# Edge lists of a four-layer graph network: the list by source built by scatters and one-hot matmuls, three other lists scattered in other stages

## Chip, cores, metric

One core of one Trainium2 chip. The metric is the device time of the whole program in microseconds (us); the profile adds the span of one execution of it.

## What is computed

The input is 3,125 nodes with 256 features, 50,000 edges (`src`, `dst`, sorted by `dst`) and 64 attributes for each edge. Eight blocks follow each other, each added to `x` after a LayerNorm; four of them walk over edges:

```python
x = x + L0_gnn(ln(x))   # attention, 4 heads: e = exp(-leaky(s[src] + d[dst])); sums of e*h[dst] by src
x = x + L0_ffn(ln(x))   # 6 experts, top 2
x = x + L1_gnn(ln(x))   # attention, 2 heads, sums by src
x = x + L1_ffn(ln(x))   # 8 experts, top 2, tokens sorted by expert
x = x + L2_gnn(ln(x))   # two layers, softmax over the edges of each dst
x = x + L2_ffn(ln(x))   # half of the tokens
x = x + L3_gnn(ln(x))   # messages x_j[dst] * (edge_attr @ G.T), sums by src
x = x + L3_ffn(ln(x))   # router: softmax over 32,768 other edges, then 4 experts
```

## The kernel before

The program is a row of stages. Each has its own buffers and semaphores, and an all-engine barrier stands ahead of its block; nothing of a stage starts before all engines have left the one before. The names in the profile's tiles begin with a letter of the stage's tag. In order: `set`, `os`, `od`, `or` (edge lists), `t0`, `e0`, `f0` (first attention), `k1`, `c1`, `m1` (first experts), `t2`, `e2`, `f2`, `k3`, `c3`, `pt3`, `st3`, `m3`, `tr3`, `od_read`, twice `t4`, `e4`, `f4`, then `k5`, `p5`, `m5`, `t6`, `e6`, `r6`, `o6`, `or_read`, `t7`, `e7`, `s7`, `c7`, `k7`, `m7`, `out`.

An edge pass (`edge_pass`, `edge_filter`) wants its edges grouped by tile of 128 nodes, padded to whole columns of 128 slots. `place_edges` makes such an order: VectorE counts the edges of each of 25 tiles (line 303), TensorE sums the counts, VectorE then ranks each edge (lines 320 to 328, 25 rounds of an equality, a scan and a predicated copy over 391 columns) and writes for each edge the row of a DRAM table to which its record goes (line 338). There are 391 columns of 128 edges for `src` and `dst`, 256 for the router. ScalarE's queue fills the table with padding records by 20 DMAs (line 278).

The records get there by `Scatter` (line 177): GpSimd issues one indirect DMA for each column of 128 edges, and at the end of its share waits until all have landed. It is run inside other stages as a job. Before the change:

- by source (`src_table`, records of 66 words: other end, local index, 64 attributes): 10 columns in `os` itself, 76 in `od`, 67 in `or`, 238 in `t0`. `e0` reads the first two words back (line 742) and unpacks them (lines 1055, 1056) ahead of its gathers.
- by destination (`dst_table`, 2 words): 36 columns in `f0`, 26 in `k1`, 6 in `c1`, 323 in `m1`.
- router (`router_table`, 2 words): 256 columns in `m3`.

`make_table` (`t0`, `t2`, `t4`, `t7`) normalizes the nodes (lines 423 to 440), multiplies them (lines 612 to 619) and stores the table of rows (line 504) from which the pass gathers (line 755). `send_tokens` (`st3`) scatters the tokens to their expert's rows with 50 indirect DMAs (line 1736). `pick_tokens` (`p5`) ranks scores on VectorE and has nothing on GpSimd after its first two instructions. `feed_forward` (`m1`, `m5`, `m7`) and `expert_groups` (`m3`) are matmuls.

```python
for n, c in enumerate(range(self.start, self.end)):
    b = (n // SB) % self.BATCHES
    if n % SB == 0 and sent[b]:
        pool.wait_ge(self.scattered[b], 16 * sent[b])
```

Of the kernel before, what the change touches and what calls it, by code (L numbers as in the profile page):

```python
# [42 lines left out]
BIG = 1e30  # L43

# [75 lines left out]
def setup(nc, k, x):  # L120

    with stage(nc, "set") as st:
        iota_i = st.sb("iota_i", [P, P], I32)
        zeroed, cast, made, loaded = (st.sem(s) for s in ("zeroed", "cast", "made", "loaded"))
# [27 lines left out]
        @block.sync  # L152
        def _(sp):
            full = (NT - 1) * P
            sp.dma_start(k.X[:, 0:NT - 1, :], x[0:full, :].rearrange("(t p) d -> p t d", p=P)).then_inc(loaded, 16)
            sp.wait_ge(zeroed, 1 + 6)
            sp.dma_start(k.X[0:REST, NT - 1, :], x[full:N, :]).then_inc(loaded, 16)
            sp.wait_ge(loaded, 1 + 32)

# [26 lines left out]
def place_edges(nc, k, tag, seg, oth, attr, table, row, rec, tile_of, hot, edges, size=SLOTS, jobs=(), own=0, begins=None):  # L186
# [8 lines left out]
    with stage(nc, tag) as st:  # L195
# [44 lines left out]
        attr_in = st.sem("attr_in")  # L240
        scatters = [Scatter(st, f"job{n}", *job) for n, job in enumerate(jobs)]
        first = Scatter(st, "first", row, rec, table, edges, 0, own) if own else None
# [3 lines left out]
        def _(pool):  # L246
# [5 lines left out]
            pool.memset(fill[:, :, 0:1], N).then_inc(fill_made, 1)  # L252
            pool.memset(fill[:, :, 1:2].bitcast(F32), -1.0).then_inc(fill_made, 1)
            for scatter in scatters:
                scatter.run(pool)
            if own:
                pool.wait_ge(filled, 1 + 16 * U * G)
                if attr is not None:
                    pool.wait_ge(attr_in, 1 + 64)
                pool.wait_ge(noted, 1 + 3)  # L260
                first.run(pool)

        @block.sync
        def _(sp):
            sp.dma_start(seg_i[:], seg).then_inc(loaded, 16)
            sp.dma_start(oth_i[:], oth).then_inc(loaded, 16)
            if attr is not None:
                for q in range(4):
                    part = slice(q * m // 4, (q + 1) * m // 4)
                    sp.dma_start(rec[:, part, :], attr[:, part, :]).then_inc(attr_in, 16)  # L270
                sp.wait_ge(attr_in, 1 + 64)

        @block.scalar
        def _(act):
            act.wait_ge(fill_made, 1 + 3)
# [3 lines left out]
            act.wait_ge(filled, 1 + 16 * U * G)  # L279

        @block.vector
        def _(dve):
# [18 lines left out]
            with dve.Fori(0, NT) as b:  # L301
                dve.wait_ge(counted, 1 + b)
                dve.tensor_scalar(hit[:, 0, :], tile_f[:], k.iota[0:pb, ds(b, 1)], 0.0, ALU.is_equal, ALU.add,
                                  accum_out=count[:, ds(b, 1)]).then_inc(counted, 1)
# [12 lines left out]
            def place(b, h, first):  # L317
                if not first:
                    dve.wait_ge(placed, 1 + b - 1)
                dve.tensor_scalar(hit[:, h, :], tile_f[:], k.iota[0:pb, ds(b, 1)], None, ALU.is_equal)\  # L320
                   .then_inc(hits, 1)
                dve.wait_ge(hits, 1 + b + 1)
                dve.tensor_tensor_scan(rank[:, h, :], ones_m[:], hit[:, h, :], start[0:pb, ds(b, 1)],
# [6 lines left out]
            place(0, 0, True)  # L330
            with dve.Fori(0, (NT - 1) // 2) as i:
                place(i * 2 + 1, 1, False)
                place(i * 2 + 2, 0, False)
# [6 lines left out]
            if attr is not None:  # L340
                dve.wait_ge(attr_in, 1 + 64)
            dve.tensor_scalar(rec[:, :, 0:1], oth_i[:].unsqueeze(2), 0, None, ALU.add).then_inc(noted, 1)
# [109 lines left out]
def make_table(nc, k, tag, w, a_far, a_near, table, near, acc=None, bias=None, guard=False, softmax=None,  # L452
# [12 lines left out]
    with stage(nc, tag) as st:  # L465
# [25 lines left out]
        def _(sp):  # L491
# [13 lines left out]
            for u in range(TG):  # L505
                sp.wait_ge(stored[u], 1 + 16 * NTG)
# [146 lines left out]
def edge_pass(nc, k, tag, table, other, local, tile_of, hot, near, acc, softmax=None, guard=False, slots=None):  # L653
# [12 lines left out]
    with stage(nc, tag) as st:  # L666
# [231 lines left out]
        def _(dve):  # L898
# [159 lines left out]
            if slots is not None:  # L1058
                note(0)
# [1778 lines left out]
```

## Time and profile before

| what | us |
|---|---|
| median of 3 runs (lowest, highest) | 6984.27 (6964.17, 6997.22) |
| the profiled execution, its own time | 6980.93 |
| its span | 6978.8 |
| busy: TensorE, VectorE, GpSimd, ScalarE | 5017.2, 3775.8, 3544.4, 2785.8 |
| `set`, `os`, `od`, `or`, `t0`, until `e0` begins | 0 to about 639.8 |

How it is read: because of the barriers the time is a sum over stages. The windows view gives each stage's length and what each engine was busy with in it; the timeline of one engine gives where a stage begins and ends on that engine. Engines are PE (TensorE), DVE (VectorE), ACT (ScalarE), POOL (GpSimd), SP (the queue that issues DMAs). Busy time of GpSimd in a scatter is the time in which it makes the DMA, and not that of the transfer.

### The profile page before, as it was taken

How to read it: one execution, taken by the hardware profiler on the slowest of the kernel's cores; microseconds unless marked ns; L12 is line 12 of the kernel's file. 1: busy time of each engine (PE TensorE's matmuls, PEld its weight loads, DVE VectorE, ACT ScalarE, POOL GpSimd, SP SyncE). 2: the span in 40 equal slices, each digit the busy share in tenths (PEclk: the TensorE clock that was granted, in tenths of full speed). 3: DMA queues.
4: the chain of work that ended last, by engine and by line, in shares of the span. 5: the costliest groups of instructions: out<-in, count | busy, mean ns of one | idle time of the engine just before them, and what ended most of it. 6: DMA issues, size and time to landing. Idle time of an engine off the chain costs nothing. (4 is left out here: it accounts for less than half of the span.)

```text
span 6978.8 us, 96161 instructions
## 1 busy us (share of the span) xinstructions
PE 5017.2 (72%) x22029; PEld 3752.3 (54%) x22029; DVE 3775.8 (54%) x14208; ACT 2785.8 (40%) x8564; POOL 3544.4 (51%) x3634
## 2 busy tenths in 40 slices
PE   0011887499778826993898588835779988799798
PEld 0011666366566615772666466624446655699576
DVE  6611776433366640113888588764347753699622
ACT  0001655422244411221787487711321124699421
POOL 3676776577277617702777277700037740477100
PEclk9965987699888758997999799958879997555699
DMA  5113444000134414552444344500025430001000
GB/s 192 30 46 41 106 106 90 15 10 10 41 106 106 91 66 155 176 176 85 105 106 104 63 105 106 100 14 13 11 79 132 131 76 2 8 8 8 18 12 18
DMA packets 400197, 500.67 MB, mean 72 GB/s; under 512 B 213760, under 2 KB 308155, under 8 KB 398620
## 3 DMA queue, kind: packets, MB, share of 16 engines
q0 software_dynamic: 150976, 312.71, 19.1%
q1 hardware_dynamic: 240156, 168.36, 8.4%
q10 hardware_dynamic: 8640, 14.97, 0.6%
q8 instruction: 139, 2.28, 0.1%
q14 instruction: 286, 2.34, 0.1%
HBM read 423.65 MB, written 72.12 MB: 71 GB/s over the span
## 5 line engine op out<-in xcount | busy, mean ns | idle before, releaser
L850 PE MATMUL e_psO<-e_ROWS,e_S 128*128 128x257 f32 (+3 forms) x4080 | 1267.6, 439 | 4.5 <-DVE e_ROWS L932 4.1
L755 POOL DMA_INDIRECT e_ROWS<-table,src_other x840 | 820.9, 977 | 394.2 <-issue 236.7
L755 POOL DMA_INDIRECT e_ROWS<-table,dst_other x880 | 846.1, 961 | 282.6 <-issue 225.4
L850 PEld LDWEIGHTS e_psO<-e_ROWS,e_S 128*128 128x128 f32 x4080 | 829.2, 236 | 77.1 <-DVE e_ROWS L932 7.1
L807 ACT ACTIVATE e_VAL<-e_S,e_FAR 128x128 f32<-128x128 f32 x2160 | 696.2, 390 | 237.6 <-DVE e_FAR L1009 220.8
L2240 POOL DMA_INDIRECT e_ROWS<-table,src_other x420 | 399.1, 950 | 629.8 <-POOLq L80 502.1
L881 PE MATMUL e_psS<-ident,e_S 128*128 128x128 f32 x2040 | 509.9, 339 | 214.7 <-DVE e_S L1021 213.6
L1532 PE MATMUL m_psA<-XT,m_W 128*128 x1440 | 407.5, 440 | 195.4 <-DMA m_W<-in_fw 132.1
L765 ACT ACTIVATE e_ST<-e_psS 128x256 f32<-128x256 f32 x1020 | 387.7, 380 | 392.7 <-PE e_psS L881 390.4
L881 PEld LDWEIGHTS e_psS<-ident,e_S 128*128 128x128 f32 x2040 | 281.2, 168 | 449.4 <-DVE e_S L1021 402.3
L865 PEld LDWEIGHTS e_psZ<-e_NB,e_ST 128*128 128x128 f32 x2400 | 393.7, 234 | 207.3 <-issue 203.1
L1595 DVE SCALAR_TENSOR_TENSOR X<-m_psB,gates,X 128x256 f32 x275 | 133.1, 484 | 681.1 <-PE m_psB L1556 666.7
L177 POOL DMA_INDIRECT src_table<-src_rec,src_row x391 | 382.1, 977 | 214.1 <-issue 118.0
L177 POOL DMA_INDIRECT dst_table<-dst_rec,dst_row x391 | 389.6, 997 | 179.6 <-issue 117.7
L865 PE MATMUL e_psZ<-e_NB,e_ST 128*128 128x2 f32 (+1 forms) x2400 | 423.7, 283 | 76.8 <-DVE e_NB L996 73.6
L1532 PEld LDWEIGHTS m_psA<-XT,m_W 128*128 128x128 f32 x1440 | 272.3, 192 | 326.7 <-issue 221.0
L796 ACT ACTIVATE e_ROWS<-e_ROWS 128x64 f32<-128x64 f32 (+1 forms) x1260 | 369.3, 356 | 171.1 <-DVE e_ROWS L940 164.3
L905 DVE TENSOR_TENSOR acc<-e_psO,acc 128x260 f32 (+1 forms) x840 | 356.8, 425 | 140.6 <-PE e_psO L850 79.4
L755 POOL DMA_INDIRECT e_ROWS<-table,r_other x320 | 355.7, 1111 | 150.7 <-issue 116.6
L873 PE MATMUL e_psV<-ident,e_VAL 128*128 128x128 f32 x1520 | 359.8, 350 | 61.5 <-ACT e_VAL L807 56.1
L788 ACT ACTIVATE e_ROWS<-e_ROWS 128x256 f32<-128x256 f32 x880 | 399.5, 501 | 0.1
L1572 ACT ACTIVATE m_H<-m_psA,m_B 128x640 f32<-128x640 f32 x180 | 142.5, 793 | 506.2 <-PE m_psA L1532 484.1
(459 smaller groups left out, 10003.1 us busy)
## 6 DMA issues: line engine op xcount, KB each, us to landing
m_W<-in_mW SPq DMA_DIRECT2D x64, 1024.0 KB, 5.5
e_ROWS<-table,src_other POOLq DMA_INDIRECT x1260, 2.8
e_ROWS<-table,dst_other POOLq DMA_INDIRECT x880, 2.8
src_table<-os_fill ACTq DMA_DIRECT2D x20, 693.0 KB
e_FE<-src_table SPq DMA_DIRECT2D x210, 64.0 KB
src_rec<-in_attr SPq DMA_DIRECT2D x3, 3234.0 KB
rows<-pt_zeros SPq DMA_DIRECT2D x4, 2048.0 KB, 13.1
m_XR<-rows SPq DMA_DIRECT2D x32, 256.0 KB
```

Source lines behind the costliest of these rows:

```text
L177: pool.indirect_dma_start(out=self.table, out_offset=bass.IndirectOffsetOnAxis(ap=self.row[0:here, c:c + 1], axis=0), in_=self.rec[0:here, ...
L755: pool.indirect_dma_start(out=ROWS[:, v, i, :], out_offset=None, in_=table, in_offset=bass.IndirectOffsetOnAxis(ap=other[:, c:c + 1], axis ...
L765: act.activation(ST[:, v, :, :], psS[:, v % 2, 0:G * P].rearrange("p (i n) -> p i n", n=P), ACT.Copy)\
L788: ins = act.activation(ROWS[:, v, i, 0:hd], ROWS[:, v, i, 0:hd], ACT.Copy, scale=ROWS[:, v, i, hd:tw])
L796: ins = act.activation(ROWS[:, v, 1, part], ROWS[:, v, 1, part], ACT.Copy, scale=ROWS[:, v, 1, h * f1 + hd:(h + 1) * f1])
L807: ins = act.activation(VAL[:, v, i, h, :], S[:, v, i, :], ACT.Copy, scale=FAR[:, v, i, h:h + 1])
L850: ins = pe.matmul(psO[:, v % 2, i % each, 0:tw], S[:, v, i, :], ROWS[:, v, i, :], start=(shared or i == 0), stop=(shared or i == G - 1))
L865: ins = pe.matmul(zeta(v)[:, i, :], ST[:, v, i, :], rhs, start=True, stop=True)
L873: ins = pe.transpose(psV[:, v % 2, n * P:(n + 1) * P], VAL[:, v, i, h, :], k.ident[:])
L881: ins = pe.transpose(psS[:, v % 2, i * P:(i + 1) * P], S[:, v, i, :], k.ident[:])
L1532: ins = pe.matmul(psA[:, n % 2, half, 0:HALF], w[:, i, c * P:(c + 1) * P], src(i, half), start=(i == 0), stop=(i == ks - 1))
L2240: pool.indirect_dma_start(out=ROWS[:, v, i, :], out_offset=None, in_=table, in_offset=bass.IndirectOffsetOnAxis(ap=other[:, c:c + 1], axis ...
```

## The change

The list by source no longer takes its attributes along. Each edge becomes one number, `256 * other + local + 1`, called its code. `os` computes the codes, the target partition and the target column of each edge, and scatters nothing. The codes then reach their slots in two ways. For columns 0 to 171 (`Spread`) VectorE makes two matrices for a column of 128 edges, `pick` (128x128, one-hot of the partition) and `put` (128x420, the code at the target column), and TensorE multiplies them and adds all 172 columns up in one PSUM bank: 75 columns in `or`, 97 in `t0`. For columns 172 to 390 (`Scatter`, records of one word into `src_words`) GpSimd scatters, 88 in `or` and 131 in `t0`. At the end of `t0` SP reads `src_words` back, and VectorE adds the bank, sets the padding and unpacks both numbers; `e0` has neither read nor unpacking.

What else moves:

- `x` is loaded in `os` and not in `set`.
- The attributes are scattered on their own (`StreamScatter`), 36 columns in `f0`, 26 in `k1`, 6 in `c1`, 323 in `m1`. They are no longer held in SBUF: GpSimd's queue loads them in pieces of 16 columns (512 KB) into three buffers, the next piece ahead of the scatters of this one. There are 3, 2, 1 and 21 pieces.
- `od` stands where `st3` stood, and the 50 DMAs of `st3` are its job (`Send`); its four small VectorE instructions go into `pt3`.
- The 391 columns by destination are scattered in `m3`; the 256 of the router in `k5` (38), `p5` (96) and `m5` (122).
- The loops of `place_edges` and `make_table` are written out; `e6` reads its attributes as whole rows of 64 words.

```diff
@@ class Spread (new)
+    BUFFERS = 6
...
+    def dve(self, dve, columns):
+        for n in range(self.dve_at, min(self.dve_at + columns, self.count)):
+            b, c = n % self.BUFFERS, self.start + n
+            if n >= self.BUFFERS:
+                dve.wait_ge(self.spread, 1 + n - self.BUFFERS + 1)
+                dve.nop(nofuse=True)
+            dve.tensor_scalar(self.pick[:, b, :], self.k.iota[:], self.codes.part[:, c:c + 1], None, ALU.is_equal)
+            dve.tensor_scalar(self.put[:, b, :], self.codes.iota, self.codes.col[:, c:c + 1],
+                              self.codes.code[:, c:c + 1], ALU.is_equal, ALU.mult).then_inc(self.put_made, 1)
+            self.dve_at = n + 1
+    def pe(self, pe, columns):
...
+            pe.wait_ge(self.put_made, 1 + n + 1)
+            pe.matmul(self.out, self.pick[:, b, :], self.put[:, b, :], start=self.opens and n == 0,
+                      stop=self.closes and n == self.count - 1).then_inc(self.spread, 1)
@@ class StreamScatter (new)
+    BUFFERS = 3
+    PIECE = 16
...
+                pool.dma_start(self.rec[b][:, 0:end - c, :], self.records[:, c:end, :]).then_inc(self.piece_in[b], 16)
+        load(0)
+        for n, (first, end) in enumerate(self.pieces):
+            b = n % self.BUFFERS
+            load(n + 1)
+            pool.wait_ge(self.piece_in[b], 16 * (n // self.BUFFERS + 1))
+            for c in range(first, end):
...
@@ place_edges
-            with dve.Fori(0, NT) as b:
+            for b in range(NT):
...
+                if spread:
+                    spread.dve(dve, 1)
...
+            for b in range(NT):
+                place(b, b % 2)
+                if spread:
+                    spread.dve(dve, 2)
...
+                then(dve.scalar_tensor_tensor(out=codes.code, in0=codes.code, scalar=float(CODE), in1=loc[:],
+                                              op0=ALU.mult, op1=ALU.add))
@@ make_table
-            with pe.Fori(0, NTG) as it:
+            for it in range(NTG):
...
+                    if spread:
+                        spread.pe(pe, 3)
+            if spread:
+                spread.pe(pe, spread.count)
...
+            if slots is not None:
+                sp.wait_ge(sent, 1 + 1)
+                sp.dma_start(back[:], slots.words.rearrange("(p c) w -> p (c w)", p=P)).then_inc(back_in, 16)
...
+                dve.tensor_tensor(back_f[:], back_f[:], spread.out, ALU.add).then_inc(read, 1)
...
@@ edge_pass
-                if slots is not None and g in (0, U):
-                    pool.wait_ge(noted, 1 + (2 if g == 0 else 2 * len(pieces)))
@@ edge_filter
-                sp.dma_start(FE[:, v, :, :], by_part[:, ds(g * G, G), 2:2 + nf]).then_inc(attr_in[v], 16)
+                sp.dma_start(FE[:, v, :, :], by_part[:, ds(g * G, G), :]).then_inc(attr_in[v], 16)
@@ program
-                cuts = [10, 86, 153, m]
+                cuts = [0, 3 * NT, 3 * NT + IN_TABLE, 3 * NT + IN_TABLE + IN_ROUTER, m]
...
-            d_cuts = [0, 36, 62, 68, m]
+            s_cuts = [0, 36, 62, 68, m]
...
-                place_tokens(nc, k, "pt3", gates[:], slot[:], weight[:], expert_of[:], rows3)
-                send_tokens(nc, "st3", XR[:], slot[:], weight[:], rows3)
+                place_tokens(nc, k, "pt3", gates[:], slot[:], weight[:], to[:], expert_of[:], rows3)
+                place_edges(nc, k, "od", a["dst"], a["src"], dst_table, dst_row[:], dst_rec[:], by_dst[2][:],
+                            by_dst[3][:], edges, jobs=[(Send, XR[:], to[:], rows3)], begins=dst_begins[:])
...
+            r_cuts = [0, 38, 134, rm]
```

## Rows read from the trace of the kernel before

**Rows 1.** Windows, all engines, by stage: length, busy (instructions), granted clock, DMA share, GB/s.
```profile
...
124.00:235.00 111.00, 3.51 (x9) 1.70 (x9) 74.88 (x156) 0.00 (x0) 78.24 (x81) 1.00 0.11 31
235.00:331.00 96.00, 3.12 (x9) 1.70 (x9) 59.70 (x158) 0.43 (x1) 65.06 (x72) 1.00 0.11 30
331.00:640.00 309.00, 32.91 (x152) 24.25 (x153) 43.43 (x144) 21.34 (x81) 229.88 (x238) 0.59 0.12 39
...
1353.00:1805.00 452.00, 406.15 (x1560) 291.29 (x1560) 145.35 (x300) 94.96 (x120) 310.33 (x323) 0.99 0.10 13
2585.00:2659.00 74.00, 0.00 (x0) 0.00 (x0) 0.76 (x4) 0.00 (x0) 48.46 (x52) 0.50 0.25 89
2659.00:3177.00 518.00, 472.31 (x2176) 397.83 (x2176) 59.02 (x128) 122.38 (x257) 244.83 (x256) 0.99 0.54 171
4586.00:4646.00 60.00, 35.24 (x150) 29.77 (x150) 32.23 (x135) 17.39 (x56) 0.00 (x0) 0.50 0.00 0
4646.00:4770.00 124.00, 0.00 (x0) 0.00 (x0) 97.69 (x153) 0.00 (x0) 0.52 (x2) 0.50 0.05 13
4770.00:4965.00 195.00, 176.60 (x720) 136.90 (x720) 24.22 (x50) 38.13 (x45) 0.00 (x0) 0.97 0.04 12
```

**Rows 2.** Windows of the scatters of line 177 alone, by stage.
```profile
...
124.00:226.00 102.00, 77.70 (x76) 1.00 0.12 33
...
331.00:634.00 303.00, 229.88 (x238) 0.59 0.12 39
1213.00:1273.00 60.00, 48.42 (x36) 0.50 0.02 1
...
1354.00:1764.00 410.00, 310.33 (x323) 0.99 0.11 14
```

**Rows 3.** Timeline of GpSimd where stages meet: start, length, instruction, idle before.
```profile
...
123.90 0.32 POOL L247 IOTA od_g_i<- 25x230 int32 x1 [4.52 <-POOLq L80]
...
224.36 0.95 POOL L177 DMA_INDIRECT src_table<-src_rec,src_row  x1 [0.30 <-issue]
235.48 0.26 POOL L247 IOTA or_g_i<- 25x170 int32 x1 [10.17 <-POOLq L80]
...
632.46 0.92 POOL L177 DMA_INDIRECT src_table<-src_rec,src_row  x1 [0.30 <-issue]
644.38 7.04 POOL L755 DMA_INDIRECT e_ROWS<-table,src_other  x1 [11.00 <-DVE src_local L1056]
...
682.46 0.94 POOL L755 DMA_INDIRECT e_ROWS<-table,src_other  x1 [7.28 <-DVE src_local L1056]
```

**Rows 4.** Timeline of VectorE, its last instructions in os, od, or.
```profile
...
109.13 0.64 DVE L354 TENSOR_SCALAR src_hot<-os_psum,os_t_f 25x420 f32<-25x420 f32 x1
...
217.18 0.39 DVE L363 COPY dst_begins<-od_psum 128x220 f32<-128x220 f32 x1 [1.25 <-PE od_psum L376]
...
312.77 0.32 DVE L363 COPY r_begins<-or_psum 128x160 f32<-128x160 f32 x1 [1.05 <-PE or_psum L376]
```

**Rows 5.** Groups by form, VectorE, 0 to 640 us: busy, mean ns, idle before.
```profile
...
L320 DVE TENSOR_SCALAR os_hit<-os_tile_f,iota 128x391 f32<-128x391 f32 x25 | 10.5, 418 | 0.0
...
L440 DVE TENSOR_SCALAR t_XN<-X,t_n_mv,t_n_rs 128x256 f32 x20 | 7.2, 424 | 0.1
...
L351 DVE TENSOR_SCALAR os_past<-os_g_f,os_end_c 25x420 f32<-25x420 f32 x1 | 0.4, 426 | 0.0
```

**Rows 6.** Groups, TensorE, 640 to 660 us, granted clock 0.5.
```profile
...
L840 PE MATMUL e_psO<-src_hot,e_ROWS_T 25*128 25x420 f32 x8 | 6.0, 922 | 0.8 <-ACT e_ROWS_T L824 0.8
```

**Rows 7.** Groups, TensorE, 1354 to 1800 us, granted clock 0.99.
```profile
...
L1532 PE MATMUL m_psA<-m_H,m_WM 128*128 128x320 f32 x480 | 133.1, 435 | 8.2 <-PE m_psA L1532 7.0 <-ACT m_H L1572 1.2
```

**Rows 8.** Timeline: the ends of f0 and m1 on VectorE, start of m1 on GpSimd.
```profile
...
1282.65 1.49 DVE L1145 TENSOR_TENSOR X<-X,f_h 128x1280 f32<-128x1280 f32 x1
...
1354.35 0.96 POOL L177 DMA_INDIRECT dst_table<-dst_rec,dst_row  x1 [4.24 <-POOLq L80]
...
1802.37 0.48 DVE L1595 SCALAR_TENSOR_TENSOR X<-m_psB,gates,X 128x256 f32 x1
```

More of the change, by code:

```diff
@@ L190, in place_edges @@
+def place_edges(nc, k, tag, seg, oth, table, row, rec, tile_of, hot, edges, size=SLOTS, jobs=(), begins=None,
+                codes=None, words=None, spread=None, x=None):
     pb, m = seg.shape
@@ L239, in place_edges @@
         filled = st.sem("filled")
-        attr_in = st.sem("attr_in")
-        scatters = [Scatter(st, f"job{n}", *job) for n, job in enumerate(jobs)]
-        first = Scatter(st, "first", row, rec, table, edges, 0, own) if own else None
+        x_in, coded = st.sem("x_in"), st.sem("coded")
+        spread = spread and Spread(st, k, *spread)
+        scatters = [kind(st, f"job{n}", *job) for n, (kind, *job) in enumerate(jobs)]
         block = st.block()
@@ L486, in make_table @@
         pad_stored = st.sem("pad_stored")
-        scatters = [Scatter(st, f"job{n}", *job) for n, job in enumerate(jobs)]
+        spread = spread and Spread(st, k, *spread)
+        if slots is not None:
+            back = st.sb("back", [P, slots.other.shape[1]], I32)
+            back_f = st.sb("back_f", [P, slots.other.shape[1]])
+            pads = st.sb("pads", [P, slots.other.shape[1]])
+            sent, back_in, read = st.sem("sent"), st.sem("back_in"), st.sem("read")
+        scatters = [kind(st, f"job{n}", *job) for n, (kind, *job) in enumerate(jobs)]
         block = st.block()
@@ L1095, in finish_attention @@
         divided, steps, exps = st.sem("divided"), st.sem("steps"), st.sem("exps")
[L1096 removed]
+        scatters = [kind(st, f"job{n}", *job) for n, (kind, *job) in enumerate(jobs)]
         block = st.block()
@@ L1244, in tokens @@
         loads = (0 if w is None else 2) + (0 if hidden is None else 2)
-        scatters = [Scatter(st, f"job{n}", *job) for n, job in enumerate(jobs)]
+        scatters = [kind(st, f"job{n}", *job) for n, (kind, *job) in enumerate(jobs)]
         block = st.block()
@@ L1391, in choose @@
         at_diff = []
-        scatters = [Scatter(st, f"job{n}", *job) for n, job in enumerate(jobs)]
+        scatters = [kind(st, f"job{n}", *job) for n, (kind, *job) in enumerate(jobs)]
         block = st.block()
@@ L1488, in feed_forward @@
         n_rest = 4 if mid is not None else 2
-        scatters = [Scatter(st, f"job{n}", *job) for n, job in enumerate(jobs)]
+        scatters = [kind(st, f"job{n}", *job) for n, (kind, *job) in enumerate(jobs)]
         block = st.block()
@@ L1774, in expert_groups @@
         made, out_made = st.sem("made"), st.sem("out_made")
-        scatters = [Scatter(st, f"job{n}", *job) for n, job in enumerate(jobs)]
+        scatters = [kind(st, f"job{n}", *job) for n, (kind, *job) in enumerate(jobs)]
         block = st.block()
@@ L2006, in pick_tokens @@
         order, lows, moved, counted = (st.sem(s) for s in ("order", "lows", "moved", "counted"))
+        scatters = [kind(st, f"job{n}", *job) for n, (kind, *job) in enumerate(jobs)]
         block = st.block()
@@ L2015, in _ @@
                                pattern=[[-1, P]], channel_multiplier=1).then_inc(lows, 1)
+            for scatter in scatters:
+                scatter.run(pool)
         @block.sync
```

338 lines of the change are left out of this document (190 added, 148 removed).

## The prediction, made before the changed kernel ran

> **What bounds the kernel now.** The windows by stage come first [rows 1]. The program is a row of stages behind barriers, so no single engine bounds it: each stage has its own. `od`, `or` and `t0` take 111, 96 and 309 us. In `t0` GpSimd is busy for 230 of 309 us and everything else for at most 43: it does nothing but scatter. The windows of line 177 alone give the price of a scatter [rows 2]: 238 in 303 us of `t0` and 323 in 410 us of `m1` are 1.27 us each (about 0.96 us of making plus 0.30 us to the next), 76 in 102 us of `od` about 1.32, and 36 in 60 us of `f0` 1.6. So the front is 391 scatters in a line. The timeline of GpSimd at the seams [rows 3] shows what lies between: GpSimd idles 4.5 us from `os` to `od` and 10.2 us from `od` to `or`, and `e0` starts its first gather 11.0 us after the last scatter. `m1` (452 us), `m3` (518) and `p5` (124) are bounded by other engines [rows 1]; what GpSimd does there is hidden as long as it ends first.
>
> **`set` and `os`.** The load of `x` leaves `set`. It was waited for at the seam to `os`, and a seam that GpSimd sets is 4.5 us at the least [rows 3]: I take -2 us, an estimate with bounds 0 and -4.5. In `os` VectorE is done at 109.8 [rows 4] and GpSimd's 10 scatters run to 119.4, the next stage starting at 123.9 [rows 3]. The scatters go; seven instructions over 391 columns come and two go. The nearest row, an equality over 391 columns, is 0.42 us [rows 5], so +2 us. The load of the attributes leaves too; VectorE's chain never waited for it. VectorE then ends at 109.8 - 2 + 2, a seam of 3 us follows: `or` starts at 112.8.
>
> **`od` leaves the front.** From 123.9 to 235.5 [rows 3]: -111.6 us.
>
> **`or`.** Before, VectorE took from 235.5 to 313.1 [rows 3, 4], 77.6 us. It gains 75 columns. `pick` is an equality over 128 columns against one per-partition scalar, below the 0.42 us of the same over 391. `put` is 420 columns with two such scalars: 0.43 us if it runs as the one-scalar form over 420 [rows 5], 0.58 if the two-scalar form of `t_XN` (0.42 for 256) grows by 1 ns a column. Back to back, the five `t_XN` of a group start 0.35 us apart, so each hides some 0.07 of its length. A column costs then 0.45 us at best, 0.67 at worst, plus a wait and a nop of up to 0.2. I take 0.73: 55 us, bounds 34 and 65. VectorE: 77.6 + 55 = 132. GpSimd: 88 scatters of 1.27 are 112, under it. TensorE: a product of 420 columns is two records; at clock 0.5 eight records take 6.0 us, 1.5 us a product [rows 6], at full clock 320 columns take 133.1/480 = 0.28 us a record, so 0.73 us a product [rows 7]. 75 of them are 55 to 112 us and run behind VectorE. Stage plus seam 135, so `t0` starts at 248.
>
> **`t0`.** GpSimd: 131 x 1.27 = 166 us. VectorE: its own 43 us [rows 1] with some 12 of waits, plus 97 x 0.73 = 71, 126. TensorE: 33 us busy [rows 1] plus 97 x 0.73 = 104, or 179 at 1.5 us. GpSimd bounds. But VectorE now works beside it all the time, and that has a price: `od` scatters at 1.32 against 1.27 with 25 equalities over 391 columns beside 76 scatters, 4.6 us or 0.18 for each; for a 128-column `pick` 0.12, so 12 us for 97. `put`, if it is of the two-scalar kind whose 256 columns take as long as 391 of the other, adds none. Stage: 0.7 + 166 + 12 = 179, then 2 us until the last has landed, 0.4 + 3 for the read-back, 5 for seven dependent instructions over 420 columns, 3 for the seam: 192. `e0` begins at 440 and not at 639.8: **-200 us**.
>
> The Trainium skill, page "SBUF — State Buffer", section "Who interferes with whom", speaks against this: `tensor_scalar` between SBUF operands may take the port pair that VectorE shares with GpSimd, and then "the other fully blocks". Read strictly, each new instruction stops GpSimd for its whole length, 0.28 + 0.43 us a column, which is the second rival below; by the rows of `od` it is under half of that.
>
> **`e0`.** Its first gather came 4.6 us into the stage, then the second 7.3 us later than it could, for the unpacking [rows 3]. Both waits are gone; the memset of the sums (the gather of 7.04 us) stays. -9 us, bounds -4 and -12, since a later gather can wait on sums anyway.
>
> **`od` in the place of `st3`.** `st3` took 74 us with VectorE idle [rows 1]. `od`'s VectorE needs from 123.9 to 217.6, 93.7 us [rows 3, 4], 50 scatters (63 us) lie beside it, seam 3: 97. **+23 us**. The four moved instructions hide under the stage's own DMA of zeros.
>
> **`m3`.** 391 x 1.263 = 494 of 518 us: hidden, cover 20 us. **`k5`, `m5`:** 38 x 1.27 = 48 under 60, 122 x 1.27 = 155 under 195 [rows 1]: 0. **`p5`:** 96 x 1.27 = 122 plus landing and seam 5, against 124 [rows 1], VectorE busy beside it: +4, bounds 0 and +12.
>
> **`StreamScatter`.** No row shows a direct DMA on GpSimd's queue. The nearest is the indirect one of as many descriptors (128 partitions), 0.96 + 0.30. Above: one descriptor for each 256 B row would be 16 times that, 15.4 us. I take 1.3, as a piece is contiguous on each partition. Each job also waits once, about 3 us, for its first piece. `f0`: GpSimd's 36 end at 1272 against 1284.1 of VectorE [rows 2, 8], 7 us more leave it inside but near the seam: +1. `k1`: hidden. `c1`: GpSimd ended last, 4.2 us ahead of `m1` [rows 8]: +5. `m1`: 409 + 3 + 21 x 1.3 = 439 from its start against 448 of VectorE [rows 8], landing and seam behind: +2, bounds 0 and +12; above 1.6 us a piece it stops being free, 21 us for each further one.
>
> The Trainium skill's "DMA: Bandwidth & Descriptors", section "Anatomy of one DMA", puts such a transfer at about 2.0 us plus its bytes at 436 GB/s, an estimate of 3.2 us for a piece; it is latency, which the piece loaded ahead hides, and changes only the first wait.
>
> **Written-out loops.** Four more `make_table` of 5 rounds: -3 us, bounds 0 and -8; in `t0` the rounds were limited by copies, not by branches.
>
> **Sum.** -200 - 9 + 23 + 4 + 1 + 5 + 2 - 3 = -177. The profiled execution took 6980.9, so 6804; it lies 3.3 under the median of the runs, so 6807 in their terms.
>
> **Rivals.**
> 1. As above, 6790 to 6825: 0.47.
> 2. Cheap columns and no interference: 0.45 us a column makes `or` 112 and not 132 us, `t0` loses the 12, `m1` and `p5` the 6. 6770. For it: waits between dependent instructions (0.2 us each) may be filled by the new ones. 0.20.
> 3. TensorE stays at clock 0.5 (1.2 GHz), where `t0` was for much of its time [rows 1]. `t0` needs about 12 until its first product, 33 + 17 for its own products, slower, and 97 x 1.5, together 207 before the read-back and not 179: +28, 6835. 0.15.
> 4. Full lock: `or`'s GpSimd 112 + 53 = 165 against 132, `t0` +56: 6896. For it the skill's rule, and `f0`'s 1.6 us a scatter beside instructions of 1.49; against it the 0.18 us of `od`. 0.10.
> 5. The other side: GpSimd writes a descriptor for each row of 256 B. At 15.4 us a piece `m1` becomes 3 + 409 + 323 = 735 us, +286; `f0`, `k1` and `c1` add some 75: about 7160. It decides from about 8 us a piece on, where the 27 pieces, less their cover, eat the 177. 0.04.
> 6. The spread doesn't relieve the front (products wait for `put` and `put` for products in turn, a round trip each): two columns a round cost 3 us more, `or` and `t0` +90: 6900. 0.04.
>
> The range reaches from rival 2 to rival 3 with the bounds of the smaller terms, 6765 to 6865. Half a per cent, about 35 us, is what a measurement of this kernel tells from no change: faster 0.94, same 0.02, slower 0.04.
>
> **What would show it.** `e0` begins at 440 (420 to 475). In `or` VectorE ends last, at 130 us from its start; in `t0` GpSimd's last scatter stands 170 to 185 us after its first and the read-back ends 10 us later. 88 and 131 scatters above 1.4 us each say rival 4. The product's two records 0.75 us apart say clock 0.5. `od` takes 97 us, `m1` and `m3` keep 452 and 518, `c1` gains 5, `p5` at most 12. A POOL record of several us for a piece says rival 5. I am wrong first if GpSimd's rate beside VectorE is not `od`'s.

## The result, and the profile after

The changed kernel takes 6874.87 us (median of 4 runs, 6868.08 to 6890.14) against 6978.51 (6964.17 to 6997.22) for the kernel before: a ratio of 0.9853, 95% interval 0.9822 to 0.9884. It is 104 us faster; 177 were predicted. The profiled executions took 6880.4 and 6980.9, with spans of 6878.6 and 6978.8.

Since the program is a row of stages, the 100.2 us between the two spans can be given out exactly. The table measures each part from VectorE's first instruction in it to its first one in the next; the last column is what the prediction had for it.

| part | before | after | difference | predicted |
|---|---|---|---|---|
| start until `e0` | 643.2 | 415.0 | -228.2 | -200 |
| `e0` | 569.7 | 557.0 | -12.7 | -9 |
| `f0`, `k1`, `c1`, `m1` | 593.0 | 599.2 | +6.2 | +8 |
| `t2` | 75.8 | 83.5 | +7.7 | up to -3 |
| `e2` to `c3` | 678.1 | 678.1 | 0 | 0 |
| `pt3` and `st3`, then `pt3` and `od` | 103.5 | 124.2 | +20.7 | +23 |
| `m3` | 516.9 | 616.8 | **+99.9** | 0 |
| `tr3` to `k5` | 1466.1 | 1462.4 | -3.7 | 0 |
| `p5` | 128.3 | 138.7 | +10.4 | +4 |
| `m5` to the end | 2204.4 | 2203.9 | -0.5 | 0 |
| sum | | | -100.2 | -177 |

So the front gave more than was promised, and one stage that was booked at nothing took 100 us away. The windows of the changed kernel, in the order and with the columns of [rows 1] (`or`, `t0`, `m1`, `t2`, `od`, `m3`, `p5`, `m5`):

```profile
102.00:236.00 134.00, 69.76 (x159) 28.32 (x159) 101.53 (x306) 0.00 (x0) 95.50 (x93) 0.90 0.04 5
236.00:413.00 177.00, 103.25 (x344) 61.91 (x344) 108.45 (x346) 22.04 (x81) 127.62 (x131) 0.81 0.09 24
1122.00:1570.00 448.00, 406.62 (x1560) 291.49 (x1560) 145.36 (x300) 95.31 (x120) 326.46 (x342) 0.99 0.18 57
1570.00:1653.00 83.00, 60.34 (x200) 34.49 (x200) 25.11 (x99) 21.93 (x81) 0.00 (x0) 0.75 0.16 48
2365.00:2456.00 91.00, 3.79 (x11) 1.97 (x12) 73.04 (x156) 0.00 (x0) 52.79 (x51) 0.50 0.25 76
2456.00:3074.00 618.00, 499.64 (x2176) 418.15 (x2175) 59.29 (x129) 122.62 (x257) 373.19 (x390) 0.92 0.57 143
4536.00:4670.00 134.00, 0.00 (x0) 0.00 (x0) 97.74 (x153) 0.00 (x0) 93.82 (x98) 0.50 0.07 13
4670.00:4867.00 197.00, 176.68 (x720) 136.91 (x720) 25.20 (x53) 39.16 (x46) 118.39 (x122) 0.97 0.05 12
```

Read `m3` against its row in [rows 1]: the same 2,176 matmuls, GpSimd busy for 373 of 618 us and so not the bound, but the DMA share went up (0.54 to 0.57) while the rate went down (171 to 143 GB/s). Transfers take longer and carry less. How that looks for a single transfer is in the DMA view of 300 us in the middle of `m3`, first before, then after (queue 1 is the one that brings the weights; then transfers of a kind, KB each, and the median us from issue to landing):

```profile
q1 hardware_dynamic: 43745, 52.69, 53.5%
...
m_W<-in_mW SPq DMA_DIRECT2D x38, 1024.0 KB, 5.5
results<-m_Y SPq DMA_DIRECT2D x19, 256.0 KB, 2.2
```

```profile
q1 hardware_dynamic: 34197, 41.26, 56.4%
...
m_W<-in_mW SPq DMA_DIRECT2D x28, 1024.0 KB, 10.5
...
results<-m_Y SPq DMA_DIRECT2D x15, 256.0 KB, 7.0
```

The block of weights lands after 10.5 us and not 5.5, the results after 7.0 and not 2.2, and 28 blocks come in where 38 did. TensorE waits for them: the waits of the stage (us in total, times, longest), before and then after, show it idle for the small table that is queued behind the weights.

```profile
PE m_psT L1882 <- DMA m_AF<-in_affine: 5.8, 2, 4.7
```

```profile
PE m_psT L1964 <- DMA m_AF<-in_affine: 96.0, 20, 8.7
```

That is 90 us more of waiting, most of the loss. Some of the rest is that the same matmuls keep TensorE busy for 499.6 us and not 472.3: its mean granted clock is 0.92 in this stage and was 0.99. While scatters run, a group's results leave 15.5 to 25 us after those of the group before; behind the last scatter, at 2944, they come every 15.5 to 16 us again. So it is the scatters that run now, or their number: 391 and not 256.

The end of `or` is the other place to look at. GpSimd's and VectorE's timelines:

```profile
223.40 0.96 POOL L172 DMA_INDIRECT src_words<-src_word,src_row  x1 [0.31 <-issue]
237.02 0.96 POOL L172 DMA_INDIRECT src_words<-src_word,src_row  x1 [12.67 <-POOLq L83]
```

```profile
213.69 0.32 DVE L445 COPY r_begins<-or_psum 128x160 f32<-128x160 f32 x1 [1.05 <-PE or_psum L462]
236.48 0.28 DVE L612 MEMSET t_zeros<- 128x260 f32 x1 [22.46 <-PEq L83]
```

VectorE is done at 214.0, GpSimd's last scatter at 224.4, and `t0` begins 12 us later. The stage took the 135 us that were predicted, but by the other engine.

### The profile page after: what moved, and what is told of

The parts are those of the page before. It is cut to its first block and busy times, and to the rows that moved or that the text cites. A ratio compares the mean times of both kernels' runs of the same rounds, so it can differ in the third digit from the quotient of the medians.

```text
span 6878.6 us, 95652 instructions
## 1 busy us (share of the span) xinstructions
PE 5189.3 (75%) x22373; PEld 3835.9 (56%) x22373; DVE 3880.8 (56%) x14558; ACT 2789.8 (41%) x8564; POOL 3802.8 (55%) x3879
## 5 line engine op out<-in xcount | busy, mean ns | idle before, releaser
L172 POOL DMA_INDIRECT dst_table<-dst_rec,dst_row x391 | 374.6, 958 | 141.9 <-issue 118.9
L212 POOL DMA_INDIRECT src_table<-m_job_rec,src_row x323 | 315.5, 977 | 103.2 <-issue 98.1
```

The costliest lines, as they stand in the source:

```text
L172: pool.indirect_dma_start(out=self.table, out_offset=bass.IndirectOffsetOnAxis(ap=self.row[0:here, c:c + 1], axis=0), in_=self.rec[0:here, ...
```

## The experiments

Fourteen kernels, and the changed one a second time (x17). Where nothing else is said, an edit is made to the changed kernel, a time is that of one run, and "m3" is measured as in the table above (616.8 us for the changed kernel, 516.9 before; some expectations say 619.7 and 518.3, which are the same stages from barrier to barrier).

### Is it the scatters, and is it their number?

```diff
-                          ..., jobs=[(Scatter, dst_row[:], dst_rec[:], dst_table, edges, 0, m)])
+                          ..., jobs=[])
```

> m3 runs without any scatter beside it; the records of the list by destination are left out, so its time alone is read. The stage took 518.3 us with the router's 256 scatters (before) and 619.7 us with the 391 by destination (after). Theory A (the scatters by destination hold up the other transfers): m3 comes back to 505 to 520 us, the landing of m_W to under 6 us and that of the results to about 2 us. Theory B (m3 became slower for another reason: memory placed elsewhere, the tables at other addresses, the clock of TensorE): m3 stays at 590 to 620 us. The whole by A is 100 us under the changed kernel, about 6775, by B about 6875.

```diff
-                          ..., jobs=[(Scatter, dst_row[:], dst_rec[:], dst_table, edges, 0, m)])
+                          ..., jobs=[(Scatter, r_row[:], r_rec[:], rtable, r_edges, 0, rm),
+                                     (Scatter, r_row[:], r_rec[:], rtable, r_edges, 0, m - rm)])
```

> m3 scatters the router's 256 columns and then its first 135 again, 391 scatters in all, and the list by destination is left out. It keeps the number and takes the other addresses. Theory A1 (number: 135 scatters more cost the 101 us, the period of a group is stretched for as long as scatters run): m3 590 to 620 us. Theory A2 (addresses: only the scatters by destination stall the queues): m3 at 515 to 530 us and landings of m_W at 5.6 us all through. If both have a share, 550 to 580.

Without scatters m3 takes 516.2 us, with 391 of the router's 517.3. Theory A holds in the form A2: the number costs nothing, as the prediction had it (391 scatters under a cover of 20 us); where they write does. B is out. The times of the whole, 7115.7 and 7114.3, are of no use and missed the 6775: with the list left out all its slots are padding, and the two passes `e4` take 753 and 751 us and not 586 and 583 (the last section comes back to it).

### Which property of the list by destination?

```diff
+class Strided(Scatter):
+    STEP = 100
+    def order(self):
+        n = self.end - self.start
+        return [self.start + i * self.STEP % n for i in range(n)]
...
-                          ..., jobs=[(Scatter, dst_row[:], dst_rec[:], dst_table, edges, 0, m)])
+                          ..., jobs=[(Strided, dst_row[:], dst_rec[:], dst_table, edges, 0, m)])
```

> The same 391 scatters by destination with the same rows and records, but the columns are taken in steps of 100 and not one after the other; nothing else moves. The edges stand sorted by destination, so column c goes to 128 rows that lie one table column (8 B) behind those of column c - 1. Theory A2a (successive scatters write into the same few lines of memory and wait for each other): apart by 100 columns they don't share, m3 falls to 515 to 540 us, landings of m_W to about 6 us. Theory A2b (it is the pattern inside one scatter, 128 rows at one fixed distance): that is kept, m3 stays at 600 to 620 us.

```diff
-                place_edges(nc, k, "od", a["dst"], a["src"], ...
+                place_edges(nc, k, "od", a["dst_dealt"], a["src_dealt"], ...
...
+    def dealt(x, pad):
+        out = np.full((P, m), pad, x.dtype)
+        full = e // P * P
+        out[:, :m - 1] = x[:full].reshape(P, m - 1)
+        out[:e - full, m - 1] = x[full:]
+        return out
```

> The list by destination gets its edges dealt in another way: partition p holds 390 consecutive edges, so a column takes 128 edges from far-apart places, and both patterns (inside a scatter and from one to the next) are broken up. The computation is complete. Theories A2a and A2b both expect m3 at 515 to 540 us and the whole 80 to 100 us under the changed kernel, 6775 to 6800, ratio to the kernel before 0.971 to 0.975. A1 and B expect no change: 6875, ratio 0.985. od keeps its 91 us, its work doesn't depend on the order.

Steps of 100 give 534.8 us for m3 and 6798.7 for the whole. That is what theory A2a had (successive scatters share memory), and it reads like its confirmation; the layouts below refute it. Dealt edges give 515.8, and 6783.57 for the whole (5 runs, 6776.06 to 6787.50), ratio 0.9711, interval 0.9697 to 0.9724. So the order in which the same edges are scattered is worth 91 us. Its 300 us of `m3` are those of the kernel before again:

```profile
q1 hardware_dynamic: 43519, 52.57, 53.3%
...
m_W<-in_mW SPq DMA_DIRECT2D x38, 1024.0 KB, 5.7
results<-m_Y SPq DMA_DIRECT2D x19, 256.0 KB, 2.2
```

What I had written on the pattern for x3 was wrong, though. A slot's number is the tile's first slot, plus the edges of lower partitions in the same tile, plus the rank in its own partition; its row in the table is `(slot mod 128) * 440 + slot / 128`. A tile of some 2,000 edges sorted by destination fills 15.6 columns, so each partition holds about 16 of them, and partition p of one column goes to slot 16p and a bit. Partitions p, p + 8, p + 16 and so on, whose slots lie 128 apart, then meet in one partition of the table, in neighbouring table columns, 8 B apart. The sharing lies inside a scatter. Worked out with this rule for 50,000 sorted random destinations: the 128 records of one scatter go into about 52 stretches of 64 B (0.40 per record), those of 16 scatters in a row into about 0.2 per record. The unsorted router and source lists have about 1 per record for one scatter, and so have dealt edges.

```diff
-    STEP = 100
+    STEP = 8
```

> As x3_column_order (m3 534.8 us), with steps of 8 columns and not 100: a scatter writes 64 B behind the one before it, where columns one after the other write 8 B behind (m3 619.7). If what successive scatters share is a stretch of memory of up to 64 B, m3 takes 530 to 540 us as with 100. If it is a larger one, some of it comes back, m3 560 to 620.

> As x3_column_order with steps of 16 columns, which is one tile: a scatter and the next write for different tiles, and what is shared between scatters is gone (0.41 of a 64 B stretch per record for one scatter and for 16). Steps of 8 (558.5 us) share some (0.42 for one, 0.33 for 16), steps of 1 most (0.40 and 0.22). Theory L expects about what 100 gave, 530 to 540 us. If the distance in the table counts, it lies between 8 and 100, 540 to 560.

558.5 and 549.1 us, both between 616.8 and 534.8. With steps of 16 the next scatter writes for another tile, so nothing is left of the sharing between scatters, and `m3` still takes 33 us more than with dealt edges. How the time hangs on the step is not shown by these: `m3` of one and the same code varies by more than the steps differ. In two kernels that change nothing in `m3` (x6 and x9) it took 589.0 and 591.9 us, in the changed kernel and its second run (x17) 616.8 and 619.6. The windows of x6 and x17:

```profile
2456.17:3045.21 589.04, 489.60 (x2172) 410.69 (x2172) 59.01 (x129) 122.64 (x257) 372.00 (x390) 0.94 0.56 150
```

```profile
2459.19:3078.81 619.62, 499.43 (x2172) 418.60 (x2172) 59.00 (x128) 122.51 (x257) 371.71 (x389) 0.91 0.56 143
```

What sets the 31 us between them is open; x6 and x9 ran on one chip and x17 on another. Between kernels with this sharing, only larger differences are read below.

To tell sharing inside a scatter from sharing between scatters, the table's layout was changed:

```diff
-            dve.scalar_tensor_tensor(out=row, in0=part_i[:], scalar=float(c_all), in1=col_i[:],
+            major, by, minor = (col_i, P, part_i) if tag == "od" else (part_i, c_all, col_i)
+            dve.scalar_tensor_tensor(out=row, in0=major[:], scalar=float(by), in1=minor[:],
```

> Only m3 is to be read. The list by destination is written at its slot number and not at partition times 440 plus column, and nothing reads it back in that order, so the list's order in the later stages is left out. Worked out from the slot rule: in the changed kernel the 128 records of a scatter lie in 0.4 x 128 different stretches of 64 B, those of 16 scatters in a row in 0.22 of a stretch per record, spread over the whole table. Here each record of one scatter has a stretch of its own, but 16 in a row have 0.20 per record, and one scatter's writes lie within 16 KB. Theory L (scatters running at once wait for each other where they write into one 64 B stretch): m3 stays at 590 to 620 us. Theory W (only records of one scatter in one stretch cost): m3 at 515 to 530.

> As x12_rows_by_slot, with the edges dealt as in x4_dealt_edges; again only m3 is to be read and the list's order later is left out. One scatter's writes lie over the whole table, no two in one 64 B stretch, and 16 in a row have 0.18 of a stretch per record: shared between scatters alone. Theory L: m3 at 590 to 620 us, as x12. Theory K (it is the concentration of the writes in a small part of the table, not the stretch they share): m3 at 515 to 530 here, and 590 or more in x12. Theory W: 515 to 530 in both.

517.4 and 517.2 us. Sixteen scatters in a row write into each other's 64 B stretches as much as in the changed kernel (0.20 and 0.18), within 16 KB in one case and over the whole table in the other, and nothing slows down. Theories L and K are out. In x12 the records of one scatter lie 16 slots, 128 B, apart: by the same rule two of them share each stretch of 256 B and four each of 512 B, and that costs nothing either. Then the reverse, more of it inside one scatter, in another layout:

```diff
-            then(dve.tensor_scalar(part_i[:], slot_i[:], P - 1, None, ALU.bitwise_and))
-            then(dve.tensor_scalar(col_i[:], slot_i[:], 7, None, ALU.arith_shift_right))
+            strips, shift, apart = (16, 4, 8 * c_all) if tag == "od" else (P, 7, c_all)
+            then(dve.tensor_scalar(part_i[:], slot_i[:], strips - 1, None, ALU.bitwise_and))
+            then(dve.tensor_scalar(col_i[:], slot_i[:], shift, None, ALU.arith_shift_right))
```

(with `apart` in the place of `c_all` in the row)

> Only m3 is to be read; the list's order in the later stages is left out. The record of a slot is written at (slot mod 16) times 3520 plus slot over 16, so the 128 records of a scatter mostly stand side by side, 8 B apart, and go into 0.32 x 128 stretches of 64 B (the changed kernel: 0.40), while the address pattern as a whole is another. The scatter's edges are in the order of the changed kernel. Theory W (records of one scatter in one 64 B stretch, written at the same time, hold up each other and the other transfers): m3 at 590 us or more. If it is the particular pattern of the changed kernel, strips of 128 B at 3520 B distance, and not the sharing: 517 us as in x12 and x13.

> x15_shared_within with the columns in steps of 100. Each scatter has the same sharing inside (0.35 of a stretch per record), scatters in a row share nothing more. In the changed kernel's pattern steps of 100 brought m3 from 619.7 to 534.8, although the sharing inside stayed. Theory W alone expects no difference to x15 here. If sharing inside costs most where the next scatters write into the same stretches too, m3 falls here to 530 to 550 and x15 stands at 590 or more.

> The changed kernel once more, for how far m3 and t2 vary between executions: m3 took 619.7 us in its profile and 589.0 and 591.9 in two kernels whose m3 is the same, t2 84 in most and 76 in two (one a loop, one written out). Expected: m3 between 589 and 620, t2 either 76 or 84.

In `m3`, x15 takes 635.8 us, x16 690.3, x17 619.6. Side by side, the windows of `m3` with rows by slot (x12) and with records side by side in one scatter (x15):

```profile
2457.76:2975.15 517.39, 471.71 (x2172) 397.48 (x2172) 59.00 (x128) 122.64 (x257) 372.98 (x391) 0.99 0.53 171
```

```profile
2450.96:3086.81 635.85, 501.12 (x2172) 419.70 (x2172) 59.00 (x128) 122.64 (x257) 371.09 (x389) 0.92 0.56 139
```

Theory W has passed both ways: every kernel whose scatters write several records into one 64 B stretch within one scatter has m3 above 534 us, every other has 515.8 to 517.4. GpSimd's busy time is 371 to 374 us in all of them: the issuing of a scatter shows nothing of it. What it doesn't explain is the size of the cost. Steps of 100 relieve the layout of the changed kernel (616.8 to 534.8) and burden that of x15 (635.8 to 690.3, where one of the expectations had no difference and the other a fall to 530 to 550). The two layouts also differ in which records meet, in the changed kernel those of partitions 8 apart, in x15 those of neighbours; no run takes this by itself. All that stays open. So does the length of the stretch: 64 B is my choice for counting and not a measured size, and x12 shows only that it is under 256 B.

### Does the spread hold up GpSimd in `or`?

```diff
-                    return codes, summed, cuts[n], cuts[n + 1], n == 0, n == 1
+                    return codes, summed, cuts[n], cuts[n + 1], n == 1, n == 1
...
-                            r_hot[:], r_edges, jobs=[by_pool(2)], begins=r_begins[:], spread=by_pe(0))
+                            r_hot[:], r_edges, jobs=[by_pool(2)], begins=r_begins[:])
```

> The changed kernel, where or gives no column to the matmuls: VectorE doesn't build the 75 pairs, GpSimd's 88 scatters stay. Those 75 columns of the list by source are left out of the sum. Theory C (VectorE's pick and put hold up GpSimd's scatters): 88 scatters fall from 1.386 us each to 1.27, 112 us in all and not 121.6, VectorE ends near 78 us, and or takes 122 to 124 us and not 134.5. Theory D (in or something else makes a scatter longer, the other work of the stage): they stay at 1.38, or stays at 134. If the seam after GpSimd is its own (10 to 12 us) it is there in both.

VectorE ends 68 us into `or` and not 112, and the 88 scatters still take 120.1 us (121.5 with the spread); `or` gets 1.3 us shorter. Theory D. Which of VectorE's instructions it is, the two timelines of the changed kernel say, GpSimd's first:

```profile
176.07 1.34 POOL L172 DMA_INDIRECT src_words<-src_word,src_row  x1 [0.30 <-issue]
177.72 0.96 POOL L172 DMA_INDIRECT src_words<-src_word,src_row  x1 [0.30 <-issue]
178.98 1.34 POOL L172 DMA_INDIRECT src_words<-src_word,src_row  x1 [0.30 <-issue]
```

```profile
176.78 0.45 DVE L399 COPY_PREDICATED or_slot_f<-or_hit,or_rank 128x256 f32<-128x256 int32 x1
...
177.92 0.49 DVE L242 TENSOR_SCALAR or_put<-col_iota,src_col,src_code 128x420 f32<-128x420 f32 x1
178.33 0.44 DVE L391 TENSOR_SCALAR or_hit<-or_tile_f,iota 128x256 f32<-128x256 f32 x1
178.81 0.75 DVE L394 TENSOR_TENSOR_SCAN or_rank<-or_ones_m,or_start,or_hit 128x256 f32<-128x256 f32 x1
179.69 0.45 DVE L399 COPY_PREDICATED or_slot_f<-or_hit,or_rank 128x256 f32<-128x256 int32 x1
```

The scatter at 177.72 lies beside a pick, a put and an equality and takes 0.96 us. The ones at 176.07 and 178.98 have a predicated copy in their last part and take 1.34. In `or` 23 scatters have only picks, puts and equalities beside them, all at 0.95 to 0.96; 24 have a scan and a predicated copy, median 1.34. In the kernel before, 17 scatters of `od` have a scan beside them and no predicated copy (four of them an equality too), all at 0.95 or 0.96: it isn't the scan. But apart from a first one at 1.31 no scatter of the two stages reaches 1.2 without a predicated copy. A copy doesn't lengthen every scatter that it meets: 8 of `od`'s stay at 0.96 beside one, and in the kernel before's own `or`, with the same 25 copies, 36 of the 37 scatters beside one stay at 0.95 to 0.97 (the other takes 1.10). What differs is where the copy falls. Where it starts 0.70 us into a scatter, the scatter takes 1.34 (23 of the 25 copies in the changed kernel's `or`); where it starts at 0.23 or 0.85 us the scatter keeps its 0.96. In `od`, 1.28 to 1.34 are those whose copy had begun up to 0.12 us ahead of them. Without the spread, in x6, VectorE makes one predicated copy for every scatter for 36 us, and there each of them is long, again with the copy at 0.70:

```profile
145.87 1.34 POOL L172 DMA_INDIRECT src_words<-src_word,src_row  x1 [0.30 <-issue]
147.51 1.34 POOL L172 DMA_INDIRECT src_words<-src_word,src_row  x1 [0.31 <-issue]
149.16 1.34 POOL L172 DMA_INDIRECT src_words<-src_word,src_row  x1 [0.30 <-issue]
```

`or` has 25 such copies with and without the spread, 23 of them at 0.70, hence the same 9 us (23 x 0.38). The Trainium skill, page "SBUF — State Buffer", section "Who interferes with whom", says that an instruction of VectorE with two inputs in SBUF contends with one of GpSimd that reads SBUF, and one with at most one such input, outside the fast modes, doesn't. By that rule the predicated copy contends, and pick and put don't unless they run in a fast mode. The trace agrees for pick and put (23 scatters at 0.95 to 0.96), and for the copy at some places in a scatter (0.70 us: 1.34) and not at others (0.23 us: 0.96); the scan, which has two inputs as well, shows nothing in the 17 scatters.

### What the shares are worth when balanced

```diff
-IN_TABLE = 97
-IN_ROUTER = 88
+IN_TABLE = 128
+IN_ROUTER = 72
...
-            r_cuts = [0, 38, 134, rm]
+            r_cuts = [0, 38, 124, rm]
```

(on top of the dealt edges)

> The dealt edges of x4_dealt_edges, and the shares moved: 128 columns of the list by source and not 97 to the matmuls in t0, 72 and not 88 of its scatters in or (so t0 has 116 and not 131), and 86 and not 96 of the router's in p5 (m5 takes 10 more, under its cover). By the trace of the changed kernel: in or VectorE becomes the last, at 112 us, and its seam is 3 us and not 12, so or 115 and not 134.5 (-19). t0's 116 scatters of 1.28 us end at 149 us and not 167 (-19), TensorE and VectorE with 31 columns more of 0.6 us near 146, just inside. p5: ten scatters less and a seam set by VectorE, 124 to 127 and not 134 (-8). Sum -46 against x4_dealt_edges, about 6738, ratio 0.964 to 0.966. If the seam of or keeps its 12 us although VectorE ends last, or takes 124 and the whole is 6748. If VectorE's columns in t0 cost 0.73 us, t0 ends 4 us later.

**6721.67 us** (5 runs, 6710.37 to 6724.06), ratio to the kernel before 0.9631, interval 0.9616 to 0.9646: 153 us faster than the changed kernel. `or`, `t0` and `p5`:

```profile
104.00:217.00 113.00, 69.65 (x159) 28.23 (x159) 101.41 (x306) 0.00 (x0) 77.82 (x71) 0.96 0.03 3
217.00:378.00 161.00, 128.84 (x410) 75.75 (x410) 129.09 (x408) 22.01 (x81) 114.93 (x117) 0.90 0.10 26
4393.00:4521.00 128.00, 0.00 (x0) 0.00 (x0) 97.50 (x152) 0.00 (x0) 86.62 (x91) 0.50 0.11 19
```

113 and not 134, 161 and not 178, 128 and not 138. The seam after `or`, on GpSimd:

```profile
201.82 1.34 POOL L172 DMA_INDIRECT src_words<-src_word,src_row  x1 [0.30 <-issue]
217.66 0.96 POOL L172 DMA_INDIRECT src_words<-src_word,src_row  x1 [14.50 <-POOLq L83]
```

Its last scatter is issued by 203.2, VectorE ends at 213.4, and the next stage starts at about 217.0, 3.7 us behind VectorE. The 12 us behind GpSimd's last scatter are hidden once that scatter ends 8 us ahead of the rest. Against x4 that is -19, -18 and -10, where -19, -19 and -8 were worked out. The whole is 62 us under x4 and not 46; the rest lies in `t6` (-6), the first `e4` (-5), `r6` (-2) and smaller ones. `t6` is a stage with two lengths (below); nothing here explains the others.

### The 8 us of `t2`

```diff
-            make_table(nc, k, "t2", ...
+            make_table_loops(nc, k, "t2", ...   # the function before; so for t40, t41 and t7
```

> The changed kernel with the table stages t2, t40, t41 and t7 again as loops and not written out (t0 stays written out). If the writing-out costs t2 its 7.7 us (TensorE stood at its lower clock for 22 us there and not for 4), t2 is back at 74.5 us. If the clock's rise there hangs on something else, t2 stays at 82 us. t40, t41 and t7 lose 0 to 2 us each.

`t2` took 75.9 us, and that read like a proof; `t40` took 3.8 us longer, `t41` and `t7` changed by less than 1. So:

> x5_balanced (6721.7 us) with t2 alone as a loop again. x9_loops_back showed t2 at 75.9 us as a loop and 83.5 written out, with t40 at 58.9 against 55.1, so only t2 goes back. Expected -7.6: 6714, ratio to the kernel before 0.962. If the rise of TensorE's clock in t2 hangs on luck and not on the form, it stays within 2 us of 6722.

6733.55 us (5 runs, 6726.40 to 6735.81), ratio 0.9635 (0.9622 to 0.9649): no gain over x5 (0.9631), and `t2` at 84.5 us, as a loop. And x14, written out, has 76:

```profile
1572.00:1648.00 76.00, 53.17 (x203) 30.95 (x204) 25.09 (x100) 22.02 (x83) 0.72 (x1) 0.84 0.16 53
```

```profile
1536.00:1620.00 84.00, 60.79 (x202) 34.76 (x202) 24.84 (x99) 22.00 (x83) 0.38 (x1) 0.74 0.14 47
```

Over all 17 traces `t2` has two lengths: 75.8 or 75.9 in four (before, x9, x14, x15) and 83.0 to 84.5 in thirteen. The same number of matmuls takes 53 or 61 us, the mean granted clock is 0.84 or 0.74. In the short ones TensorE is at full clock some 5 us after its first matmul, in the long ones it stays at half (1.2 of 2.4 GHz) for some 23 us. The form of the loop doesn't set which; what does is open. `t6` is alike: 176.5 to 176.9 us at a mean granted clock of 0.72 in three traces (x2, x5, x9), 182.5 to 183.2 at 0.70 in the other fourteen. x2 and x9 have the short length without x5's edit, so the 6 us that x5 gains there over x4 need not be of it.

## Why the prediction was wrong, point by point

**The step that failed** is the one for `m3`: "391 x 1.263 = 494 of 518 us: hidden, cover 20 us". It counted GpSimd's time alone. Its count held (x2: 391 scatters of the router's list, 517.3 us), the conclusion didn't (616.8), because what moved into `m3` wasn't more of the same scatters but others, whose records meet in the same stretches of memory, in the one stage whose DMA share was 0.54 [rows 1]. The same list had lain in `m1` before, at a DMA share of 0.10 [rows 1], and the sign was there to be read in a view that the prediction didn't take. While the list by destination was scattered, the 256 KB blocks of `m1`'s weights landed after 8.8 us; after the change, with the attribute records beside them, after 2.8. The two differ in more than the list, so this is a sign and no proof. Before, then after:

```profile
m_W<-in_ew SPq DMA_DIRECT2D x9, 256.0 KB, 8.8
```

```profile
m_W<-in_ew SPq DMA_DIRECT2D x9, 256.0 KB, 2.8
```

It cost nothing there: TensorE waits for a block of weights only once, at the start of the stage. With dealt edges, everything else as changed, the kernel takes 6783.6 us, 23 below the forecast, in the range; the other terms, whose misses follow, gave more than was forecast in all (200 us without `m3` and not 177).

**`set`, `os`: `or` starts at 112.8.** It started at 101.9. `set` gave 6.7 us and not 2, outside its bound of 4.5 (`os` began at 12.5), and VectorE's `os` took 83 us instead of 88, although instructions were added. The 25 counting and 25 ranking rounds are no longer loops, which I had priced for the table stages alone. x6 shows what that is worth where nothing else is added: VectorE's part of `or` is 68.4 us there and was 77.6.

**A column: 0.73 us (bounds 0.45 and 0.67 plus waits).** It was 0.58: VectorE's part of `or` is 112.1 us with 75 columns and 68.4 without (x6). In the timeline a put starts 0.20 us after its pick and the next instruction 0.41 after the put. So `or` had 112 us of VectorE and not 132, 11 from the column and 9 from the loops. The mis-sized term is the wait and nop of up to 0.2.

**`or`: VectorE-bound, 132 + 3.** The sum of 135 was met by chance (134.5): VectorE 112, but GpSimd 122.5 and then a seam of 12, so this step missed in its mechanism. I had read both kinds of seam, 4.5 and 10.2 us [rows 3], and taken the short one, since I had VectorE end last; x5, where it does, has 3.7.

**`t0`: 192.** 177.2. Interference of 0.12 us a pick was the error, 12 us of it: the 131 scatters took 1.28 us each. I had laid `od`'s longer scatters to the equalities; they go with the predicated copies. The tail was 10 us from the last scatter to the next stage, and 13.4 in the sum (2 + 3.4 + 5 + 3): the seven instructions took 3.2 us and not 5, the read-back 3.7 and not 5.4.

```profile
407.97 0.38 DVE L670 CAST t_back_f<-t_back 128x420 f32<-128x420 int32 x1 [47.08 <-DMA t_back<-src_words]
...
410.75 0.38 DVE L682 TENSOR_SCALAR src_local<-col_iota_i 128x420 f32<-128x420 int32 x1
```

**`e0`: -9.** -12.7, just outside its bounds of -4 and -12. **`od` for `st3`: +23.** +20.7. **`f0` to `m1`: +8.** +6.2. A piece, taken at 1.3 us, cost GpSimd 0.58; at one descriptor for each 256 B it would have been 15.4:

```profile
L203 POOL DMA_DIRECT2D m_job_rec<-in_attr x21: 579/579/584, 1117.5 to 1523.1; - x21
```

The wait for the first piece, taken at about 3 us, was 3.2 us in `f0` and 5.1 in `m1`.

**`p5`: +4, bounds 0 and 12.** +10.4: the last of the 96 scatters ends 11.4 us ahead of GpSimd's first in `m5`. It is again the seam that GpSimd sets; 5 us stood in my sum. **`k5`, `m5`: 0.** Right. **Written-out loops: -3.** About right for the later stages (-3.7 from `tr3` to `k5`), too little for the front.

**The rivals.** The second (cheap columns, no interference) had the mechanism of the front: picks and puts cost GpSimd nothing. Its price of a column, 0.45 us, was too low (0.58), and its 112 us for VectorE's `or` came out only with the 9 us of the loops. The third (TensorE at 1.2 GHz in `t0`) and the sixth (products and puts in turn) did not happen: TensorE was done at 363.5, 41 us ahead of GpSimd's last scatter, at a granted clock of 0.81. The fourth, the full lock by pick and put (the prediction's paragraph on the Trainium skill calls it the second by mistake), is refuted by x6. The fifth is refuted by the row above. None of the six had the scatters as a cause of slower transfers of others, and that is why the range was too narrow on the slow side.

## What to carry over

Work that is moved under another stage's cover has to be priced in each resource it touches, and for DMAs issued by an idle engine that is the memory they write to and not only the issue: ask in what order they write, and whether the records of one DMA fall side by side. Put an indirect DMA that does so where the transfers have slack, or deal its rows out so that they lie apart; here that cost nothing on the device and gave back 91 us. Before moving them, look at how long the other queues' blocks take to land beside them where they are now, also in a stage that isn't held up by it. And a stage that GpSimd ends costs some 8 us more than one that it leaves early, so its share should end that much before the others'. A two-valued stage such as `t2` turns a single profile into a false proof, and `m3` with its 31 us between runs of the same code does so for small effects: take several profiles of each kind.

## What the runs showed of the hardware beyond this

- 8 B records written by one indirect DMA into common 64 B stretches slow down other queues: 1 MB blocks land after 10.5 us and not 5.5, while the indirect DMA's own issue stays at 0.96 us. The Trainium skill, page "DMA: Bandwidth & Descriptors", section "Specifications", says that a transfer below 512 B makes the engines read, modify and write. That several such records in one stretch have to follow each other would be one explanation; no run here shows it.
- An edge pass over a list of padding alone (x1 and x2), where all 128 rows of each gather are the same row of the table, took 753 and 751 us (the two `e4`) and not 586 and 583. That the repeated row is the cause was not tested.
- Behind GpSimd's last scatter the program's next DMA could be issued after 1.3 us (in `t0`, where it waits for the landing), but an all-engine barrier took 12 (after `or`), and 11.4 after `p5`.
